# Two 16-head attentions: the first tile's scores ahead of batch 1's queries, and the tiles' banks dealt out anew

**Profile.** One profiled execution on the slowest core, in us unless ns is written; L12 is line 12 of the kernel. 1 busy time (PEld: TensorE's weight loads), 2 busy tenths in 40 slices (PEclk: granted clock), 3 DMA queues, 4 the chain that ended last, 5 costly groups with the idle time before them and its releaser, 6 DMA issues.

```text
span 483.8 us, 8176 instructions
## 1 busy us (share of the span) xinstructions
PE 438.0 (91%) x2857; PEld 323.3 (67%) x2857; DVE 317.2 (66%) x760; ACT 238.6 (49%) x443; POOL 109.3 (23%) x166
## 2 busy tenths in 40 slices
PE   8879999999999999998999888899997797999566
PEld 4758889999999999777999665464543343444225
DVE  3737787777777777657433876631569764176995
ACT  3656767777677776445344222254337124413722
POOL 4660007124040000125150451600002220010400
PEclk9989999999999999979999997999999998999979
DMA  6959700000000000000000000000000000000001
GB/s 162 267 148 105 45 1 2 0 0 0 0 0 0 0 1 1 0 1 1 1 1 0 0 1 0 2 1 1 1 0 1 1 1 0 1 2 0 0 1 45
DMA packets 29086, 9.66 MB, mean 20 GB/s; under 512 B 18015, under 2 KB 28545, under 8 KB 29057
## 3 DMA queue, kind: packets, MB, share of 16 engines
q1 hardware_dynamic: 27804, 8.66, 10.7%
q10 hardware_dynamic: 1253, 0.61, 0.4%
HBM read 8.74 MB, written 0.52 MB: 19 GB/s over the span
## 4 chain that ended last, share of the span: by engine, by line
PE 67%; DVE 20%; ACT 5%; issue 3%; DMA 2%; SPq 1%; POOL 1%; DVEq 0%; ACTq 0%; POOLq 0%
PE bank L896 6%; PE bank L501 6%; PE bank L503 6%; PE bank L502 6%; PE bank L1037 6%; PE bank L886 5%; PE bank L885 5%; PE bank L496 4%; PE bank L917 3%; PE bank L1229 3%; PE bank L1234 2%; PE bank L1208 2%; DVE unit_max L1868 2%; DVE max L2089 2%; DVE hT L2265 2%
## 5 line engine op out<-in xcount | busy, mean ns | idle before, releaser
L496 PE MATMUL bank<-ones 128*128 128x512 f32 (+1 forms) x142 | 69.7, 622 | 3.1 <-POOL ident L572 1.8
L1838 DVE TENSOR_TENSOR probT_lo<-bank,probT_hi 128x512 fp32r<-128x512 f32 (+1 forms) x80 | 55.1, 689 | 23.7 <-ACT probT_hi L1513 23.6
L1513 ACT ACTIVATE probT_hi<-bank 128x512 fp32r<-128x512 f32 (+1 forms) x80 | 47.6, 595 | 42.6 <-PE bank L896 42.6
L1831 DVE TENSOR_REDUCE neg_max<-bank 128x1 f32<-128x589 f32 x64 | 49.2, 768 | 20.2 <-PE bank L886 18.9
L1504 ACT ACTIVATE shared<-bank,neg_max 128x589 f32<-128x589 f32 x64 | 48.0, 749 | 6.7 <-DVE neg_max L1831 6.7
L660 POOL TENSOR_TENSOR rstd<-var_eps,minus_half 128x4 f32<-128x4 f32 x14 | 14.7, 1049 | 159.1 <-DVE var_eps L1785 159.1
L896 PE MATMUL bank<-ident,shared 128*128 128x128 f32 (+1 forms) x320 | 48.0, 272 | 0.4 <-ACT shared L1504 0.4
L496 PEld LDWEIGHTS bank<-ones 128*128 128x128 f32 x142 | 26.8, 206 | 27.3 <-issue 23.9
L896 PEld LDWEIGHTS bank<-ident,shared 128*128 128x128 f32 (+1 forms) x320 | 39.8, 142 | 2.7 <-ACT shared L1504 0.6
L2089 DVE TENSOR_REDUCE max<-bank 128x8 f32<-128x616 f32 x32 | 24.0, 794 | 17.1 <-PE bank L1163 17.0
L2011 DVE SCALAR_TENSOR_TENSOR x_residual<-bank,gate,x_residual 128x128 f32<-128x128 f32 x64 | 17.9, 345 | 22.3 <-PE bank L1037 22.3
(11 more groups left out here) (381 smaller groups left out, 1005.3 us busy)
## 6 DMA issues: line engine op xcount, KB each, us to landing
shared<-in_mask_Bx16xSxS_bk SPq DMA_DIRECT2D x8, 154.0 KB, 7.9
shared<-in_L_xattn_Wkv SPq DMA_DIRECT2D x8, 128.0 KB, 4.6
w<-in_L_ffn_W SPq DMA_DIRECT2D x1, 1024.0 KB
shared<-in_L_xattn_Wq SPq DMA_DIRECT2D x4, 128.0 KB, 5.4
x_residual<-in_x ACTq DMA_DIRECT2D x2, 256.0 KB, 5.4
shared<-in_L_xattn_Wo SPq DMA_DIRECT2D x4, 128.0 KB, 5.3
out_x<-x_residual SPq DMA_DIRECT2D x1, 256.0 KB, 2.3
out_x<-x_residual SPq DMA_DIRECT2D x2, 128.0 KB, 1.8
```

Of the source, the lines that this page charges most:

```text
L496: nc.tensor.matmul(bank[:, at, 0:blocks * P].rearrange("p (n m) -> p n m", n=blocks), ones[:], ones[:].unsqueeze(1).to_broadcast([P, block ...
L1513: nc.scalar.activation(probT[HI][0:n, SLOT[c], :], bank[0:n, PT_BANK[b][c], :], ACT.Copy)\
L1831: nc.vector.tensor_reduce(neg_max[:, b, i:i + 1], scores0(i), AX.X, ALU.max, negate=True)\
L1838: nc.vector.tensor_tensor(probT[LO][0:n, SLOT[c], :], bank[0:n, PT_BANK[b][c], :], probT[HI][0:n, SLOT[c], :].bitcast(F32), ALU.subtract). ...
```

**Starting point.**

| what | us |
|---|---|
| median of 3 runs (lowest to highest) | 482.29 (479.91 to 489.06) |
| profiled execution: its time, its span | 485.79, 483.8 |
| TensorE busy (share of the span) | 438.0 (91%) |
| VectorE busy | 317.2 (66%) |
| ScalarE busy | 238.6 (49%) |
| chain that ended last: PE, DVE, ACT | 67%, 20%, 5% |
| 32 maxima of scores (L2089), each | 0.79 |
| first attention, masks and scores of tile 3, from the start of its masks to the start of the next tile's | 1.42 (309.75 to 311.17) |
| granted TensorE clock from 299 to 302, 302 to 306, 306 to 316, 382 to 400 | 0.58, 0.89, 1.00, 1.00 |

**Reference program.**

```python
def _L2_xattn_ref(q, k, v, mask, Wq, bq, Wk, bk, Wv, bv, Wo, bo):
    ...
    qh, kh, vh = (proj(q, Wq, bq), proj(k, Wk, bk), proj(v, Wv, bv))
    scores = jnp.einsum('bhqd,bhkd->bhqk', qh, kh) / math.sqrt(DH)
    scores = jnp.where(mask, -jnp.inf, scores)
    attn = jax.nn.softmax(scores, axis=-1)
    out = jnp.einsum('bhqk,bhkd->bhqd', attn, vh)
    out = out.transpose(0, 2, 1, 3).reshape(b, -1, D)
    return out @ Wo + bo
...
x = x + _L2_xattn_ref(_layernorm(x, axis=-1), ctx_1024, ctx_1024, mask, ...)
x = x + _L2_ffn_ref(...)
x = x + _L3_xattn_ref(_layernorm(x, axis=-1), ctx_1024, ctx_1024, ...)
x = x + _L3_ffn_ref(...)
```

**Change tried.** Tile 0's scores are issued before batch 1's queries, with batch 1's transposes still ahead of both. ScalarE copies batch 0's queries (high part) before batch 1's transposed activations. Tiles 0, 1 and 3 of batch 0, like all of batch 1, now take banks 0 to 3, and tile 2 alone takes banks 4 to 7. The waits follow: tile 1 waits for the maxima of tile 0, tile 3 for those of tile 1, tile 4 for those of tile 3. The warming matmul before tile 1 is now ahead of it in bank 4, and behind batch 1's queries.

```diff
--- before.py
+++ after.py
@@ -232,7 +232,7 @@
 
 
         def scores_at(t):
-            return NS if t < TPB and t % 2 else 0
+            return NS if t == 2 else 0
 
         o16T = queries
         sum16T = scratch[:, 0:B * S].rearrange("p (b s) -> p b s", b=B)
@@ -1123,9 +1123,10 @@
 
             def attention16(n, k):
 
+                def turned_in(b):
+                    norm_transposes(k, tiles=range(TPB * b, TPB * (b + 1)))
+
                 def queries_of(b):
-                    norm_transposes(k, tiles=range(TPB * b, TPB * (b + 1)))
-                    keep_warm(5 - b, 1, 2)
                     pe.wait_ge(xnT_b_ok[b], k)
                     nc.tensor.matmul(bank[:, 6 + b, :], w16[:, n, WQ, :], xnT[:, b, :], start=True, stop=True)\
                         .then_inc(q16_in_psum, 1)
@@ -1139,10 +1140,11 @@
                     if t == 0:
                         pe.wait_ge(q16_hi_ok, B * n + 1)
                     elif t == 1:
-                        keep_warm(at, 1)
+                        pe.wait_ge(max16_ok, 2 * (NT * n + 1))
+                    elif t == 2:
                         pe.wait_ge(q16_hi_ok, B * (n + 1))
                         pe.wait_ge(q16_copied, n + 1)
-                    elif t <= TPB:
+                    elif t == TPB - 1:
                         pe.wait_ge(max16_ok, 2 * (NT * n + t - 1))
                     else:
                         pe.wait_ge(max16_ok, 2 * (NT * n + t))
@@ -1260,11 +1262,17 @@
                     if part == len(pieces[b]) - 1:
                         last.then_inc(res_in_psum, 1)
 
+                turned_in(0)
+                keep_warm(5, 1, 2)
                 queries_of(0)
-                queries_of(1)
+                turned_in(1)
+                keep_warm(4, 1, 2)
                 pe.wait_ge(kv16_spread, (2 + B * NR) * (n + 1))
                 pe.wait_ge(strips_made, 4)
-                for t in range(TPB + 1):
+                scores(0)
+                queries_of(1)
+                keep_warm(4, 1)
+                for t in range(1, TPB + 1):
                     scores(t)
                 shift_transposes(0)
                 if n == 0:
@@ -1621,7 +1629,6 @@
                 for b in range(B):
                     act.wait_ge(xT_in_psum, NT * k + TPB * (b + 1))
                     nc.scalar.activation(xnT[:, b, :], bank[:, 4 + b, :], ACT.Copy).then_inc(xnT_b_ok[b], 1)
-                for b in range(B):
                     act.wait_ge(q16_in_psum, B * n + b + 1)
                     nc.scalar.activation(q16[HI][:, b, :], bank[:, 6 + b, :], ACT.Identity,
                                          bias=vec_cols[:, row:row + 1]).then_inc(q16_hi_ok, 1)
```

**After the run.** New time over old: 1.0101, so slower.

| | before | after |
|---|---|---|
| median of 21 runs each (lowest to highest), us | 482.3 (479.91 to 489.17) | 487.95 (484.23 to 489.93) |
| profiled execution: its time, its span, us | 485.79, 483.8 | 486.84, 484.8 |

The ratio of after to before is 1.0101, with a 95% interval of 1.0077 to 1.0125: about 5 us slower, where 1.9 us were forecast. The two medians differ by 5.65 us; the ratio leaves out runs more than 1.5% above the fastest of their kernel, and the medians keep them. The two profiled executions differ by only 1.05 us. The reason is that the profiled execution of before carried low-clock stretches ahead of and at the start of its first attention that the one of after did not, as the line of granted clock in the page shows. This is the page of after: span, TensorE's busy time, clock in 40 slices.

What follows compares the result with a forecast made beforehand. Taken as bound by one serial path where the change acts: queries, scores of tiles 0 to 4, VectorE's row maxima, shift transposes. Delays of 1.7 us (second attention) and 0.2 us (first) gave 482.3 + 1.9 = 484.2 us, range 481.0 to 487.0.

Steps and rivals of the forecast that it cites:

- The mechanism of the banks: Second attention: first maximum about 1.1 us earlier, given back by tile 1's wait; tile 4 behind tile 3's maximum, transposes 1.7 us later.
- the maxima of tiles 1 to 3: Second attention: tile 1's maximum at 389.8, tile 2's at 391.6, tile 3's at 393.4, ending at 394.95.
- 0.2 us was forecast for the transposes: First attention: third tile's maximum still ends near 312.6, tile 4's scores near 314.1, against transposes at 313.94: 0.2 us.
- The serial sum: Both attentions: shift transposes delayed by 1.7 us in the second and 0.2 us in the first, 1.9 us together.
- the first part: Second attention: shift transposes 1.7 us later, a delay that the chain through ScalarE's exponents keeps.
- the sum's missing term for the clock: The forecast sum held only 1.7 + 0.2 us of delayed transposes, nothing for a clock lowered by TensorE's idle wait.
- the case of over 2%: Over 2% slower would need TensorE's idle wait for tile 3's maximum to lower the clock for long: 3%.
- the likeliest case: Whole kernel: 482.3 + 1.9 = 484.2 us; within 2% of before: 96%.
- The range: Whole kernel: 481.0 to 487.0 us around 484.2 us.

**Why the prediction was wrong.**

The main cause of the loss is TensorE's clock. Tile 4's scores now wait, with TensorE idle for 1.60 us, for the maxima of tile 3, whose banks they share; behind that wait the granted clock stood at half (1.2 instead of 2.4 GHz) for 6.8 us in each of the two attentions. One otherwise unused matmul put into that wait in both attentions, which shortens no other work, kept the clock at 1.00 there and took the median from 487.95 us to 483.45 (22 runs; the kernel before, run beside them, 482.5). The traces show the price directly. With and without that matmul, batch 0's shift transposes started within 0.04 us of each other, counted from the attention's start; batch 1's shift, behind the slowed stretch, came 1.71 us later in the first attention and 2.66 us later in the second where the waits were left open.

- **The mechanism of the banks was right.** It was forecast that the first maximum comes 1.1 us earlier, that the banks give this back, and that the shift transposes come later because tile 4 no longer runs beneath tile 3's maximum. In the second attention the first maximum came 0.92 us earlier, the fourth tile's ended within 0.11 us of where it ended before, and the transposes came 1.08 us later. The forecast had 1.7 us there: it put the maxima of tiles 1 to 3 0.3 to 0.5 us too late.
- **In the first attention 0.2 us was forecast for the transposes, and about 0.7 us came.** Counted from ScalarE's first copy they started at 13.92 us. The profiled execution of before is no measure here, since its clock was at half from about 300 to 303; a run of the kernel before with only tile 4's wait changed and filled, at full clock there, had the fourth tile's maxima end at 11.87 us, and before's 1.32 us more would put the transposes at 13.19. The maxima ended earlier after, at 11.62; what was not in the sum is that both VectorE operations on the shift now ran beside GpSimd's and took 2.17 us instead of 1.19. TensorE, done with tile 4's scores, waited 0.61 us for the shift, so without this the transposes would have come about 0.1 us later and not 0.7. The Trainium skill, "Advanced Engine Details and Errata", section "VectorE Performance Modes", Mode Summary, says that VectorE's second port into SBUF is shared with GpSimd, and that GpSimd's instructions and those of VectorE that use two ports block each other. The trace fits that, as the two operations ended 0.04 and 0.07 us behind a GpSimd operation; that they use two ports no run here shows.
- **The serial sum was about right, in part by luck.** 1.9 us were forecast. At a granted clock of 0.958, runs of after and before differ by 1.73 us, and at 0.975 by 1.73 us again (with one run of after there); the parts above make 1.08 + 0.73 = 1.8. But the forecast had 1.7 for the first part and 0.2 for the second: one was too large by 0.6 us and the other too small by 0.5, and the two misses nearly cancelled.
- **The step that failed is the sum's missing term for the clock.** The forecast named TensorE's idle wait as a way to lose clock, but only for the case of over 2%, at 3%, and put nothing for it in the likeliest case. The median clock over the span was 0.961 after and 0.975 before, or 37.9 against 24.0 us at half clock. The 147 runs of the two kernels and seven variants between them show 0.28 us of time for one us at half clock, so 13.9 us are 3.9 us. With the 1.7 us above that is 5.6, and 5.65 was measured. The traces put the two stretches behind the waits at 4.4 us, as told above.
- **Why 0.28 and not one half:** likely because part of what runs while the clock is low waits for VectorE and ScalarE, whose maxima (1.51 us for two) and exponents (1.94 us for two) took the same at either level. The traces show that the price depends on the place: 6.8 us at half clock behind tile 4's wait cost 1.71 us in the first attention and 2.66 in the second, while 3.4 us late in the second attention (409.4 to 412.9, where TensorE was busy throughout, VectorE idle and ScalarE busy 0.60 us) cost 1.70. That is the changed kernel with only the second attention's wait filled: its second attention took 44.86 us against 43.16 with both filled, counted from ScalarE's first copy of activations to its last of averages, and up to batch 1's shift the two traces agree within 0.02 us. The Trainium skill, "TensorE: Matmul & The Clock Gate", section "Terms", puts the penalty of throttled time at that time multiplied by one minus the clock's share, which is half of it here. That would be 7.0 us for the 13.9, where the runs show 3.9: here it is too high on average, and right for the late stretch (1.70 of 3.4 us).
- **The range was too narrow for a kernel whose runs move with the clock.** Runs of before alone lie between 480 and 489 us, in groups by their granted clock. A change that only shifts how often a low-clock stretch comes moves the median by whole steps: from 482.5 to 487.11 us between the groups of before at 0.975 and at 0.958.

How the two halves of the change share in it: with the new banks but the old order the kernel took 489.49 us, 2.9 us above before at equal clock; with the new order but the old banks 485.33 us, 1.4 us above. The early start of tile 0 needs tile 1 out of the banks of batch 1's queries, and the banks that allow this make tile 4 wait.

Not settled is why the same 1.6 us of waiting costs the clock more in the changed kernel. With this wait alone put into the kernel before, the median rose to 484.88 us and the clock stayed at 1.00 behind it in the second attention; an unused matmul in that wait then won nothing (485.05 us), though the clock was at 1.00 behind both waits: its trace had 6.8 us at half clock at 226.8 and again at 373.6 us instead. So what is shown of the filling holds for the changed kernel. Filling the wait in the changed kernel's first attention alone gave 485.02 us, and in its second alone 487.41 us (four runs); the first seems to matter more, and what in the work around it decides was not tried. It may reach further than its own attention: 3.4 us at half clock ahead of the second attention and 3.4 us late in it stand in all three traces of the new banks with the first wait open (373.0 to 376.5 and 410.5 to 414.0 in the changed kernel), and in none of the three with it filled.

**What to carry to other kernels.**

When a change turns a hidden step into an idle wait of TensorE, price the wait twice: its own serial time, and the stretch at half clock that may follow it, by rows of the kernel at either level. Here the serial part was 1.7 us and the clock's part 3.9 us in the medians, from two waits of 1.6 us. If such a wait must stay, a matmul whose result nobody reads, put where TensorE would idle, is worth trying before the order is changed back: here it won 4.5 of the 5.65 us. It has to be tried and not assumed: in the kernel before, with the same wait put in, it won nothing.

Where runs fall into groups by granted clock, compare kernels at equal clock as well as by medians: the first tells the serial cost, the difference of the two the clock's.

**What the runs showed of the hardware that was not expected.**

- A stretch at half clock behind a wait lasted about 6.8 us in both attentions of the changed kernel, though TensorE was busy nearly throughout it (4.92 of 5.00 us from 395.30 to 400.30).
- It need not follow an idle wait. Five traces show eight waits of 1.6 us ahead of tile 4's scores. With six the clock fell, for 6.8 us in four and for 3.4 us in two; in five it fell 0.7 to 1.7 us behind the wait's end, and in one (the new banks with the old order, first attention) it fell at 309.6, just before the wait ended at 309.81. Behind two it stayed at 1.00: the second attention of the kernel before with this wait put in, and the second attention of the changed kernel with only the first one's wait filled. Behind the eight waits with an unused matmul in them, with 0.39 to 0.54 us idle, it did not fall. The Trainium skill, "TensorE: Matmul & The Clock Gate", section "A second HAM failure mode: psum-queue depth-cycling", tells of a kernel whose clock swings because TensorE idles briefly between groups of matmuls while it cycles through PSUM banks. The traces here agree in so far as the clock fell at waits of 1.6 us for banks that maxima free, in six cases of eight.
- Two VectorE operations on 128x64 elements took 1.00 and 1.17 us beside GpSimd's operations, and 0.20 and 0.22 us in the second attention, where GpSimd was idle.
